# Reordering the seam between two attention passes: values and feed-forward blocks in turn, relative products on two banks

## What was changed

The list of the seam is put in another order: H4 to H7 stand one by one between V4 and V7, R0 to R3 stand between the query blocks Q4 to Q7, and B0 to B3 stand ahead of P0. The five relative products of the seam go to banks 6 and 7 in turn; the later ones stay in bank 0. Waits are put where the banks now ask for them. Q4 waits for the values in banks 0 and 1, Q5 for all. The router's sum moves from step 12 to step 17, and the load that follows it waits for its input rather than for itself.

```diff
-BETWEEN = jobs("T0 O0 O1 T1 A0 O2 O3 T2 T3 A1 N0 A2 A3 Q0 Q1 X0 Q2 N1 Q3 X1 N2 N3 X2 P0 P1 V0 H0 P2 X3 V1 H1 "
-               "P3 H2 V2 V3 H3 P4 V4 V5 H4 V6 V7 H5 M0 M1 H6 H7 Q4 Q5 Y0 Y1 Q6 M2 Q7 R0 M3 Y2 B0 B1 B2 B3 "
-               "p0 F0 R1 p1 Y3 F1 R2 p2 F2 R3 p3 F3 R4")
+BETWEEN = jobs("T0 O0 O1 T1 A0 O2 O3 T2 T3 A1 N0 A2 A3 Q0 Q1 X0 Q2 N1 Q3 X1 N2 N3 X2 B0 B1 B2 B3 P0 P1 V0 H0 P2 X3 V1 "
+               "H1 P3 H2 V2 V3 H3 P4 V4 H4 V5 H5 V6 H6 V7 H7 M0 M1 Q4 R0 Q5 Y0 R1 Q6 Y1 M2 R2 Q7 M3 Y2 R3 "
+               "p0 F0 p1 Y3 F1 p2 F2 R4 p3 F3")
...
+RELS_IN_SEAM = 5
...
-USUM_AT = 12
+USUM_AT = 17
...
                 if k == NB:
+                    pe.wait_ge(v_act.sem, v_act.at(it, 6))
+                    pe.wait_ge(v_dve.sem, v_dve.of(it, lt, V_DVE))
+                if k == NB + 1:
                     pe.wait_ge(v_act.sem, v_act.at(it, NW // 4))
-                    pe.wait_ge(v_dve.sem, v_dve.of(it, lt, V_DVE))
...
             if job == "R":
-                if k == 0:
-                    pe.wait_ge(q_taken.sem, q_taken.of(it, lt, CH * NB - 1))
-                if k == 1:
+                if k == 0 and after:
+                    pe.wait_ge(h_taken.sem, h_taken.at(lt - 1, CH * NB))
+                pe_rel(pe, it, lt, k)
+                if k == 4:
                     pe.wait_ge(q_taken.sem, q_taken.of(it, lt, CH * NB))
                     pe.wait_ge(k_taken.sem, k_taken.of(it, lt, CH * NB))
-                pe_rel(pe, it, lt, k)
...
+        def rel_bank(n):
+            return ps[6 + n % 2 if n < RELS_IN_SEAM else 0]
+
...
-            if n >= 1:
+            if n > RELS_IN_SEAM:
                 pe.wait_ge(rel_taken.sem, rel_taken.at(lt, n))
+            elif 2 <= n < RELS_IN_SEAM:
+                pe.wait_ge(rel_taken.sem, rel_taken.at(lt, n - 1))
             for j in range(TB):
                 t = tb * TB + j
-                dst = ps[0][:, j * NW:(j + 1) * NW]
+                dst = rel_bank(n)[:, j * NW:(j + 1) * NW]
...
                 if n == USUM_AT and p:
-                    pe.wait_ge(rel_taken.sem, rel_taken.at(lt, NSTEP))
+                    pe.wait_ge(oT_taken.sem, oT_taken.of(it, lt, NB))
                     pe_usum(pe, p - 1)
...
                     if n == 3 and lt is not None:
+                        pe.wait_ge(rel_taken.sem, rel_taken.at(lt, RELS_IN_SEAM))
                         pe.wait_ge(v_act.sem, v_act.at(it, NW // 4))
...
                     if b == 0:
                         pe.wait_ge(rel_taken.sem, rel_taken.at(lt, NSTEP))
-                        if p:
-                            pe.wait_ge(usum_taken.sem, usum_taken.at(p - 1, 2))
...
             nc.scalar.activation(relT[hp % 2][:, :, tb * TB:(tb + 1) * TB],
-                                 ps[0][:, :].rearrange("p (t w) -> p w t", w=NW), ACT.Copy)\
+                                 rel_bank(n)[:, :].rearrange("p (t w) -> p w t", w=NW), ACT.Copy)\
                 .then_inc(rel_taken.sem, 1)
...
             if job == "B" and p is not None:
                 if k == 0:
                     dve.wait_ge(tt_in.sem, tt_in.at(p, 32))
+                dve.wait_ge(xn2_ready.sem, xn2_ready.at(it, k + 1))
...
-                        sp.wait_ge(usum_ready.sem, usum_ready.at(p - 1, 2))
+                        sp.wait_ge(u_added.sem, u_added.at(p - 1, 2))
```

## The computation

```python
def _swin(x, Wqkv, Wout, bout, Wrel, rcb, rpb, pos):      # windows of 64 tokens, 8 heads of 32
    q, k, v = split(x @ Wqkv.T)
    content = einsum('bhwtd,bhwsd->bhwts', q + rcb, k) * DKEY ** -0.5
    rel_logits = einsum('bhwtd,hpd->bhwtp', q + rpb, rel_k)     # rel_k = pos @ Wrel.T
    attn = softmax(content + _rel_shift(rel_logits))
    return einsum('bhwts,bhwsd->bhwtd', attn, v) @ Wout.T + bout

def helper(x, i):                                          # 4 layers, tokens rolled by 32 between them
    x = x + _swin(_ln(x, ln1g[i], ln1b[i]), ...)
    h = _ln(x, ln2g[i], ln2b[i]) @ W1[i].T + b1[i]         # 128 -> 256
    h = relu(_dwconv(h, Wdw[i], bdw[i]))                   # depthwise, 3 taps along the tokens
    return x + h @ W2[i].T + b2[i]

# then the experts; their router needs the mean over the tokens of each image:
logits = mean(x, axis=1) @ Wr + br
```

## The kernel as it stood

| | |
|---|---|
| median of 3 runs | 4722.15 us (4719.59 to 4722.88) |
| profiled execution | 4733.1 us, span 4731.2 us |
| granted TensorE clock, mean | 0.961 |
| TensorE (PE) busy | 4307.5 us, 91% |
| TensorE weight load (PEld) busy | 3454.2 us, 73% |
| VectorE (DVE) busy | 3680.9 us, 78% |
| ScalarE (ACT) busy | 2187.4 us, 46% |
| GpSimd (POOL) busy | 1050.4 us, 22% |

### One profiled run, no edit

The page is one execution under the profiler, slowest core; times in us unless marked ns, Lnnn a source line. Parts: engine busy times, 40 slices in busy tenths (PEclk is TensorE's granted clock), DMA queues, the critical chain, the costliest instruction groups (busy, mean ns, idle before and its releaser), DMA issues. The chain is left out here.

```text
span 4731.2 us, 167210 instructions
## 1 busy us (share of the span) xinstructions
PE 4307.5 (91%) x69348; PEld 3454.2 (73%) x69348; DVE 3680.9 (78%) x8729; ACT 2187.4 (46%) x3902; POOL 1050.4 (22%) x1269
## 2 busy tenths in 40 slices
PE   7999799999998999999989999999998998999687
PEld 5777577777776777777777777777777777777465
DVE  6888778777777877777777877777878888887556
ACT  3334345545544545554444545454444444444333
POOL 4444211111111111111111111111112222222455
PEclk9999799999999999999989999999999999999899
DMA  2222211111121111111211111112121222222253
GB/s 68 71 71 66 53 47 49 51 48 51 47 54 42 51 48 51 48 48 47 54 42 47 49 50 52 48 47 54 42 55 53 58 64 64 64 60 69 65 145 94
DMA packets 401316, 271.03 MB, mean 57 GB/s; under 512 B 20381, under 2 KB 382613, under 8 KB 400629
## 3 DMA queue, kind: packets, MB, share of 16 engines
q1 hardware_dynamic: 380149, 194.00, 14.6%
q10 hardware_dynamic: 20480, 67.13, 5.7%
HBM read 125.01 MB, written 68.94 MB: 41 GB/s over the span
## 5 line engine op out<-in xcount | busy, mean ns | idle before, releaser
L1157 DVE TENSOR_REDUCE mx<-ps 128x8 f32<-128x512 f32 x640 | 439.3, 686 | 426.8 <-PE ps L604 379.3
L552 PE MATMUL ps<-QA,RA 128*128 128x32 bf16 x8192 | 675.0, 177 | 41.4 <-ACT kE L853 25.9
L552 PEld LDWEIGHTS ps<-QA,RA 128*128 128x128 bf16 x8192 | 628.1, 96 | 93.9 <-issue 54.4
L552 PE MATMUL ps<-QC,RC 128*128 128x32 bf16 x8192 | 669.6, 176 | 3.1 <-issue 2.9
L552 PE MATMUL ps<-QA,RB 128*128 128x32 bf16 x8192 | 669.5, 176 | 3.1 <-issue 3.0
L1413 POOL TENSOR_SCALAR rstd<-mv 128x4 f32<-128x4 f32 x320 | 85.1, 266 | 2503.6 <-DVE mv L1043 2311.8
L552 PEld LDWEIGHTS ps<-QA,RB 128*128 128x128 bf16 x8192 | 628.8, 96 | 3.7 <-issue 2.0
L552 PEld LDWEIGHTS ps<-QC,RC 128*128 128x128 bf16 x8192 | 626.7, 96 | 4.5 <-issue 4.4
L927 ACT ACTIVATE PT<-ps 128x512 f32<-128x512 f32 x640 | 381.3, 596 | 490.8 <-PE ps L616 490.8
L629 PE MATMUL ps<-Vd,PT 128*64 128x66 f32 (+1 forms) x10240 | 445.1, 231 | 23.0 <-DVE osb L1174 22.1
L1161 DVE TENSOR_TENSOR S<-ps,mx 128x512 f32<-128x512 f32 x640 | 442.6, 692 | 21.9
(11 more groups left out here) (179 smaller groups left out, 9336.1 us busy)
## 6 DMA issues: line engine op xcount, KB each, us to landing
xs<-a_scr SPq DMA_DIRECT2D x64, 512.0 KB, 4.2
xr<-a_scr SPq DMA_DIRECT2D x64, 512.0 KB, 4.3
a_scr<-xr SPq DMA_DIRECT2D x48, 512.0 KB, 3.3
t_scr<-xr SPq DMA_DIRECT2D x32, 512.0 KB, 4.0
QC<-QA ACTq DMA_DIRECT2D x64, 256.0 KB, 3.8
QA<-QA ACTq DMA_DIRECT2D x64, 256.0 KB, 3.4
QC<-kE ACTq DMA_DIRECT2D x64, 256.0 KB, 3.8
QA<-kE ACTq DMA_DIRECT2D x64, 256.0 KB, 3.7
```

The source lines that it names most:

```text
L552: last = nc.tensor.matmul(dst, r[:, hp, 2 * (WIN - 1 - t):2 * (2 * WIN - 1 - t)], q[:, hp // 2, hp % 2, t, :], start=i == 0, stop=i == 2, ...
L1157: own.made(nc.vector.tensor_reduce(mx[:, n % 2, :], bank, AX_X, ALU.max))
```

## Forecast, written ahead of the run

TensorE was taken to set the seam's pace, VectorE possibly taking over. Gains of 118 us for 31 seams and 8 for the router's sum, less 10 for early additions, gave 4722 - 116 = 4606 us, range 4570 to 4660.

## On the chip

Run time went down by 2.7%.

The changed kernel takes 4592.17 us (median, 4588.30 to 4596.87) against 4722.47 us before: a ratio of 0.9726, 95% interval 0.9709 to 0.9743. It is 130 us faster.

A forecast was written before the change was run, and what follows sets the result against it.

The forecast's parts named there:

- The router's sum: Router's sum: 7 waits of 2.1 us, at most 15 us, of which 8 us were counted as gain.
- The first hole and the clock: Before the last feed-forward product: wait of 2.32 us becomes some 1.2, winning 1.1 us, plus 1.7 us of slow clock after.
- The second hole: Before the first relative product: wait for a query block's eviction goes, 0.84 us a seam, with products on two banks.
- One seam: Between two attention passes: 1.1, 1.7, 0.84 and some 0.2 us of smaller holes sum to 3.8 us won.
- The term of 118 us for 31 seams: All seams between attention passes: 3.8 us won in each, times 31, gives 118 us.
- The early additions: Last layer: additions moved earlier delay VectorE's parts there, a loss of 10 us.

## Looking back

### Why the prediction was right, and what it had wrong

The change took 130 us off 4722 us; 116 us were forecast, 4606 us in a range of 4570 to 4660. The direction, the mechanism of the seam and the time of one seam were right. Three terms of the sum were wrong, and in part they cancelled. The seams, with the last layer's early additions, were counted at 118 - 10 = 108 us and brought 101, which is near by luck: 118 was too high, and the 10 had the wrong sign. The router's sum was counted at 8 us and brought 30.

**The main cause of the gain is that TensorE, which sets the pace of the seam between two passes, no longer stands idle there and no longer falls to the low clock.** With the router's sum put back alone, so that only the seam differed from the kernel before, the kernel took 4622.51 us for 4723.16: 101 of the 130 us. In the seams of layers 0 to 2 TensorE's idle time from the eviction of the first transposed block to that of the sixth relative product went from 3.97 to 1.58 us, its time lost to the clock from 1.62 to 0.00, and the stretch from 47.98 to 44.31 us.

**The first hole and the clock: right.** It was said that the last feed-forward product waits 2.32 us because ScalarE evicts two blocks of values ahead of the feed-forward block whose bank it needs, that the next products run at the lower clock for it, and that with values and feed-forward blocks in turn a hole of some 1.2 us would stay, for VectorE's copy of a value block, without the low clock. The hole that stayed is 0.87 us, since the last feed-forward product ended some 0.4 us later than was reckoned, and the products behind it took 1.12 and 1.02 us, where they had taken 1.92 and 1.84. The feed-forward block that was waited for is evicted 3.2 us earlier than before. With that alternation alone the kernel took 4664.20 us, 59 us less, and none of 18 seams had a slow clock. The granted clock was 0.51 from 2086.30 to 2089.70, which is the lower of the two levels, 1.2 GHz, after TensorE had stood idle for 2.32 us; behind the 0.87 us it stayed at 1.00. The Trainium skill, "TensorE: Matmul & The Clock Gate", Part 1, says that the clock follows how busy TensorE has been recently; the trace agrees, 0.51 behind the long hole and 1.00 behind the short one. Whether the price falls due isn't fixed by the hole, though: with the same idle time, and only the relative products moved, the slow clock came in 8 of 18 seams, where it had been 17 of 18 (one profiled execution of each kernel).

**The second hole: right for the place of the products, wrong for the banks.** The wait ahead of the first relative product, 25.9 us over the span, is gone, since those products now stand between the query blocks and fill TensorE while ScalarE evicts; that stretch has no idle time left. That they take two banks in turn, which the prediction also counted on, does nothing: with all five in one bank the kernel took 4590.88 us. Between two of them lie 1.7 us of query products, and the bank is free before the next one. The place was the lever, not the bank. With the alternation and the early additions already in, the moved products took a seam of layers 0 to 2 from 45.31 to 44.27 us.

**One seam: right in the seam, too high behind it.** 3.8 us were forecast, and 3.67 were measured in layers 0 to 2. But the pass that follows got 0.50 us longer, which the sum took as unchanged, so 3.17 us arrived. The term of 118 us for 31 seams was mis-sized by that; the whole of the seam, the last layer with it, was worth 101 us. The half microsecond comes with the new place of the relative products, as the run with them alone has it (52.69 us for 52.25) and the one with the alternation alone has not (52.10). Of it, 0.3 us a pass (0.39 for 0.10) is idle time of TensorE in which it waits for nothing that the profile shows; the cause stays open. With the moved products TensorE also comes, at a change of layer, to the products that need the next layer's weights before these have landed: it waits 19.3 us in all for their load, where it had waited 7.4 and stood idle 4.2 more with no releaser shown; with the products alone moved these waits were 19.5 us, with the alternation alone 7.5.

**The router's sum: the step that failed.** The prediction took a wait for GpSimd, 15.0 us in 7 times, to be the router's sum and counted 8 us. That line was the scores of the first attention, and it is 15.0 us after the change too. The sum's own line had 46.3 us in 15 times before, 13 of them (32.1 us) within the passes of the last layer and two (14.2 us) behind the last pass. Those two are still there; the 13 are gone, and 7 waits for ScalarE, 4.8 us, stand in their place. With the sum at step 17 alone the kernel took 4691.74 us, 31 us less: each of the last passes lost 3.3 us less to idling and 2.8 us less to the low clock behind it (the two overlap), and was 4.8 us shorter.

**The early additions: the wrong sign.** The last layer's additions of the first input were moved to an earlier place in the list, and 10 us were taken off for it, as they would delay VectorE's parts. They are a gain there: at their old place ScalarE had to wait for them before it could evict the first relative product, since they read the buffer it writes, and TensorE waited behind it. With the alternation alone the last layer won nothing, and that wait of TensorE grew from 12.0 to 20.4 us, ScalarE's wait for the additions from 13.1 to 21.5; with the additions put early as well TensorE's fell to 2.8 us, ScalarE's was gone, and the kernel took 4642.01 us, 22 us less than with the alternation alone (28 us less if each is compared with the kernel before that ran beside it). So the pieces are not independent: the alternation pays in the last layer only with the additions moved. That the three runs of one part each (alternation, moved products with early additions, router's sum: 59, 39 and 31 us) add up to 129 is partly luck. In layers 0 to 2 the alternation and the moved products win 2.79 and 1.26 us alone and 3.17 together, because both take away the same low clock (1.62 us a seam before, none with the alternation, 0.76 with the moved products); in the last layer it is the other way round, nothing and 2.39 us alone, and 4.75 together.

### What to carry to other kernels

Where an engine's evictions for two consumers stand in one queue, look at which of them the next product waits for, and put the doubled ones behind it: here the order of eight jobs was worth 59 us. Fill the stretch in which the evicting engine sets the pace with products whose inputs are ready long before, and look first whether a second bank is needed for them: here 1.7 us of other products lay between two of them, an eviction took 0.60 us, and the second bank was worth nothing. Before a wait in the list of waits is put into a sum, find the instruction that its line number stands for, and for a job that moves look for the buffers it frees, not only for the time it takes.

### What the runs showed of the hardware that was not expected

The same idle time did not always bring the low clock. With 3.06 us of idle time of TensorE between the first eviction of a transposed block and that of the fifth query block, the kernel before lost 1.7 us to it in 17 of 18 seams of layers 0 to 2, and the kernel with the router's sum alone moved, with 3.04 us, in 16 of 18. With 3.04 us too, and relative products between the query blocks behind the hole, it came in 8 of 18. Where it came it cost 1.6 to 1.9 us in each of these kernels. These are counts from one profiled execution of each; how much they differ between executions wasn't looked at, and what decides it stays open.
